# A two-layer recurrent block: the turned probabilities' low part, the transposes and the down products move to later places in the unit

### What does this kernel compute?

```python
scores = jnp.einsum('bhqd,bhkd->bhqk', q, k) * scale
attn = jax.nn.softmax(scores, axis=-1)
out = jnp.einsum('bhqk,bhkd->bhqd', attn, v)
...
def expert_step(acc, ws):
    gw, uw, dw, ce = ws
    out = jax.nn.silu(x @ gw) * (x @ uw) @ dw
    return (acc + ce[:, None].astype(out.dtype) * out, None)
moe_out, _ = jax.lax.scan(expert_step, jnp.zeros_like(x), (gate_w, up_w, down_w, combine.T))
shared = jax.nn.silu(x @ s_gate_w + s_gate_b) * (x @ s_up_w + s_up_b) @ s_down_w + s_down_b
return (moe_out + shared).reshape(b, s, h)
```

### What does the change do?

- On PE the transposes of unit n-1 move from between the two halves of a slot's items to behind both, just ahead of the values of unit n-2.
- On ACT the high part of the turned probabilities is written at the start of the slot after next (unit n-2 in slot n, ahead of the exponentials), where it was unit n-1 in the middle of slot n.
- On DVE the low part of unit n-2 is written in slot n right behind the maximum; it was the low part of unit n-1, ahead of the second half of the items.
- The pieces come in the order G(K), D0(K-2), U(K), D1(K-2); they came as G(K), U(K), D0(K-1), D1(K-1). The expert activations `hid` have three buffers, where they had two.
- The gating and the sum of the output of a step are placed from the slot in which its down products end (`MERGE_AT`).

```diff
@@ -920,7 +920,7 @@
 
     N = BATCH * H1
     L = MT * NSTEP
-    NJ, NPS, NSTK, NGU, ND, NCB = 3, 1, 3, 3, 3, 3
+    NJ, NPS, NSTK, NGU, ND, NCB, NHID = 3, 1, 3, 3, 3, 3, 3
     SLOTS = range(-H1, N + 5)
     T, Q, V, S_, P_, LOG, CMB, GU, DH = 4, 12, 12, 4, 12, 20, 4, 12, 6
     COST = {"T": T, "Q0": Q, "Q1": Q, "V": V, "P0": P_, "P1": P_, "L": LOG, "C": CMB, "G": GU, "U": GU, "D0": DH, "D1": DH}
@@ -947,8 +947,7 @@
     def cost(job):
         return COST[job[0]] if job[0] in COST else S_
 
-    PIECES = [x for K in range(L) for x in (("G", K), ("U", K), ("D0", K - 1), ("D1", K - 1)) if x[1] >= 0]
-    PIECES += [("D0", L - 1), ("D1", L - 1)]
+    PIECES = [x for K in range(L + 2) for x in (("G", K), ("D0", K - 2), ("U", K), ("D1", K - 2)) if x[1] >= 0 and not (K >= L and x[1] == K)]
     ITEMS, left, credit = {}, list(PIECES), 0.0
     for n in SLOTS:
         ITEMS[n] = attn_jobs(n)
@@ -963,6 +962,7 @@
     U_AT = {n: [K for K in range(L) if AT["U", K] == n] for n in SLOTS}
     HID_AT = {n: [K for K in range(L) if AT["U", K] + 1 == n] for n in SLOTS}
     SUM_AT = {AT["D1", MT * (s + 1) - 1] + 1: s for s in range(NSTEP)}
+    MERGE_AT = {max(n + 2, 2 * H1 * (s + 1) + 6) + 2 * i: (s, i) for n, s in SUM_AT.items() for i in range(4)}
 
     def halves(n):
         k = (len(ITEMS[n]) + 1) // 2
@@ -1012,7 +1012,7 @@
         nb, sm, ri = (n_.sb(s, [P, 3, 2]) for s in ("nb", "sm", "ri"))
         gt, ga = n_.sb("gt", [P, 2, STEP]), n_.sb("ga", [P, 2, STEP])
         gz = n_.sb("gz", [P, STEP])
-        hid = n_.sb("hid", [P, 2, 2, STEP], F32R)
+        hid = n_.sb("hid", [P, NHID, 2, STEP], F32R)
         wgu, wd = n_.sb("wgu", [P, NGU, 2, 512], F32R), n_.sb("wd", [P, ND, 2, D], F32R)
         cb = n_.sb("cb", [P, NCB, STEP])
         lg, eq, oh, oh2 = (n_.sb(s, [P, TT, E]) for s in ("lg", "eq", "oh", "oh2"))
@@ -1173,7 +1173,7 @@
 
                 def hid_lo(K):
                     pool.wait_ge(S["hid_hi"], K + 1)
-                    pool.tensor_tensor(hid[:, K % 2, 1, :], ga[:, K % 2, :], hid[:, K % 2, 0, :], ALU.subtract).then_inc(S["hid_lo"], 1)
+                    pool.tensor_tensor(hid[:, K % NHID, 1, :], ga[:, K % 2, :], hid[:, K % NHID, 0, :], ALU.subtract).then_inc(S["hid_lo"], 1)
 
                 def gate_out(s, i):
                     yy = y[:, i, :].rearrange("p (t d) -> p t d", t=2)
@@ -1195,7 +1195,6 @@
                 pool.memset(vp[:, :, :, :].bitcast(F32), 0.0).then_inc(S["vp_zeroed"], 1)
                 for n in SLOTS:
                     b, u = divmod(n, H1)
-                    s, r = divmod(n - 2 * H1, 2 * H1)
                     if b + 1 < BATCH:
                         if u in (3, 4, 5):
                             root_rms(b + 1, u - 3)
@@ -1209,8 +1208,9 @@
                         spread(b, 3)
                     if u == 15 and 0 <= b + 1 and b + 3 < BATCH:
                         pow_x(b + 3)
-                    if 0 <= s < NSTEP - 1 and r in (6, 8, 10, 12):
-                        (gate_out if r in (6, 10) else merge)(s, (r - 6) // 4)
+                    if n in MERGE_AT and MERGE_AT[n][0] < NSTEP - 1:
+                        s, i = MERGE_AT[n]
+                        (merge if i % 2 else gate_out)(s, i // 2)
                     if 0 <= n + 1 < N:
                         normalise(n + 1)
                     for K in HID_AT[n]:
@@ -1314,9 +1314,9 @@
                         wait_free(act, ("U", K))
                     else:
                         act.wait_ge(S["cmul"], routed_before(K) + 1)
-                    if K >= 2:
-                        act.wait_ge(S["down_done"], 2 * (K - 2) + 2)
-                    act.activation(hid[:, K % 2, 0, :], ga[:, K % 2, :], ACT.Copy).then_inc(S["hid_hi"], 1)
+                    if K >= NHID:
+                        act.wait_ge(S["down_done"], 2 * (K - NHID) + 2)
+                    act.activation(hid[:, K % NHID, 0, :], ga[:, K % 2, :], ACT.Copy).then_inc(S["hid_hi"], 1)
 
                 def y_tanh(s):
                     for i in range(2):
@@ -1328,6 +1328,8 @@
                     b, u = divmod(n, H1)
                     s, r = divmod(n + 12, 2 * H1)
                     first, second = halves(n)
+                    if 0 <= n - 2 < N:
+                        turn_hi(n - 2)
                     if b + 1 < BATCH:
                         if u in (8, 11):
                             k_hi(b + 1, (u - 8) // 3)
@@ -1344,8 +1346,6 @@
                         job_out(item)
                     for K in HID_AT[n]:
                         hid_hi(K)
-                    if 0 <= n - 1 < N:
-                        turn_hi(n - 1)
                     for item in second:
                         job_out(item)
                     if n in SUM_AT:
@@ -1524,6 +1524,9 @@
                         dve.wait_ge(S["score_full"], n + 2)
                         dve.tensor_reduce(nb[:, (n + 1) % 3, :], PS[(n + 1) % NPS][:, :].rearrange("p (t k) -> p t k", t=2), AX.X,
                                           ALU.max, negate=True).then_inc(S["max_ready"], 1)
+                    if 0 <= n - 2 < N:
+                        dve.wait_ge(S["turn_hi"], n - 1)
+                        dve.tensor_tensor(pt[:, n % 2, 1, :], PT[:, :], pt[:, n % 2, 0, :], ALU.subtract).then_inc(S["turn_free"], 1)
                     if n in SUM_AT:
                         y_sum(SUM_AT[n])
                     if n - 1 in SUM_AT:
@@ -1549,9 +1552,6 @@
                     if 0 <= n + 1 < N:
                         dve.wait_ge(S["exp_ready"], n + 2)
                         dve.reciprocal(ri[:, (n + 1) % 3, :], sm[:, (n + 1) % 3, :]).then_inc(S["sum_inv"], 1)
-                    if 0 <= n - 1 < N:
-                        dve.wait_ge(S["turn_hi"], n)
-                        dve.tensor_tensor(pt[:, (n - 1) % 2, 1, :], PT[:, :], pt[:, (n - 1) % 2, 0, :], ALU.subtract).then_inc(S["turn_free"], 1)
                     for item in second:
                         job_out(item)
                 if SLOTS[-1] in SUM_AT:
@@ -1572,7 +1572,7 @@
                         for tt in (2 * half, 2 * half + 1):
 
                             o = Y[half][:, (tt % 2) * D:(tt % 2 + 1) * D]
-                            hh, hl = (hid[:, m % 2, q, tt * P:(tt + 1) * P] for q in range(2))
+                            hh, hl = (hid[:, m % NHID, q, tt * P:(tt + 1) * P] for q in range(2))
                             pe.matmul(o, hh, wh, start=(k == 0 and tt % 2 == 0), stop=False, skip_group_check=True)
                             pe.matmul(o, hh, wl, start=False, stop=False, skip_group_check=True)
                             i = pe.matmul(o, hl, wh, start=False, stop=(k == MT - 1), skip_group_check=True)
@@ -1681,10 +1681,10 @@
                         scores(n + 1)
                     for item in first:
                         do_item(item)
+                    for item in second:
+                        do_item(item)
                     if 0 <= n - 1 < N:
                         turn(n - 1)
-                    for item in second:
-                        do_item(item)
                     if 0 <= n - 2 < N:
                         values(n - 2)
 
```

### What did one profiled run look like?

How to read it: one execution, slowest core, us unless ns; L and a number is a source line. 1 busy time by engine, 2 the same in 40 slices (tenths; PEclk the granted TensorE clock), 3 DMA queues, 4 the chain that set the end, 5 groups by cost and what they waited for, 6 DMA issues and landing times. The chain is left out here.

```text
span 1548.4 us, 25705 instructions
## 1 busy us (share of the span) xinstructions
PE 1390.1 (90%) x8880; PEld 1234.8 (80%) x8880; DVE 928.1 (60%) x1794; ACT 821.1 (53%) x2167; POOL 776.7 (50%) x760
## 2 busy tenths in 40 slices
PE   2599999999999999999985995899888899988896
PEld 1489988999988999988984884778777878877786
DVE  6356566565566566565653445667666676666554
ACT  2144455544555444554442552566766677666663
POOL 4244354443453444443420465576567557665855
PEclk9799999999999999999997998999999999999999
DMA  6432334332344323323206581332323223231341
GB/s 247 129 94 52 86 92 133 91 86 55 103 118 110 85 75 80 106 79 96 53 17 198 194 310 55 111 117 81 97 85 114 82 89 110 83 128 58 122 133 46
DMA packets 82832, 162.55 MB, mean 105 GB/s; under 512 B 16304, under 2 KB 27376, under 8 KB 79632
## 3 DMA queue, kind: packets, MB, share of 16 engines
q1 hardware_dynamic: 82704, 160.91, 34.1%
HBM read 101.54 MB, written 17.37 MB: 77 GB/s over the span
## 5 line engine op out<-in xcount | busy, mean ns | idle before, releaser
L404 POOL TENSOR_TENSOR a_pr<-a_pr,a_ri 128x512 f32<-128x512 f32 x128 | 133.4, 1042 | 321.2 <-DVE a_ri L524 321.2
L439 ACT ACTIVATE a_pr<-a_score,a_nb 128x256 f32<-128x256 f32 x256 | 119.1, 470 | 276.6 <-DVE a_nb L516 276.6
L1165 POOL TENSOR_TENSOR l_pr<-l_pr,l_ri 128x512 f32<-128x512 f32 x128 | 134.0, 1047 | 166.6 <-DVE l_ri L1551 162.0
L1296 ACT ACTIVATE l_pr<-l_score,l_nb 128x256 f32<-128x256 f32 x256 | 119.2, 471 | 160.2 <-DVE l_nb L1525 160.2
L55 PE MATMUL a_job<-a_xs,s_wh 128*128 128x512 f32 x384 | 156.5, 408 | 12.4 <-DVE x L478 12.4
L56 PE MATMUL a_job<-a_xs,s_wh 128*128 128x512 f32 x384 | 152.7, 398 | 0.0
L57 PE MATMUL a_job<-a_xs,s_wl 128*128 128x512 f32 x384 | 152.0, 396 | 0.0
L516 DVE TENSOR_REDUCE a_nb<-a_score 128x2 f32<-128x512 f32 x128 | 88.5, 692 | 95.4 <-PE a_score L581 93.2
L1554 DVE TENSOR_TENSOR l_pt<-l_turn,l_pt 128x512 fp32r<-128x512 f32 x128 | 87.8, 686 | 85.3 <-ACT l_pt L1304 85.3
L1658 PE MATMUL l_turn<-s_ident,l_pr 128*128 128x128 f32 x512 | 79.2, 277 | 30.3 <-DVE l_pt L1554 25.8
L529 DVE TENSOR_TENSOR a_pt<-a_turn,a_pt 128x512 fp32r<-128x512 f32 x128 | 87.5, 684 | 24.5 <-ACT a_pt L447 24.5
(11 more groups left out here) (236 smaller groups left out, 4808.2 us busy)
## 6 DMA issues: line engine op xcount, KB each, us to landing
l_wgu<-wgu_scratch SPq DMA_DIRECT2D x56, 512.0 KB, 3.3
a_sk<-a_rotk SPq DMA_DIRECT2D x384, 64.0 KB, 2.0
a_xs<-xn_scratch SPq DMA_DIRECT2D x16, 1024.0 KB, 5.6
a_sq<-a_rotq SPq DMA_DIRECT2D x256, 64.0 KB, 2.0
l_wd<-wd_scratch SPq DMA_DIRECT2D x56, 256.0 KB, 2.7
a_raw<-in_w SPq DMA_DIRECT2D x30, 256.0 KB, 2.9
wgu_scratch<-f_split SPq DMA_DIRECT2D x14, 512.0 KB, 4.8
f_praw<-in_moe_w SPq DMA_DIRECT2D x14, 384.0 KB, 5.8
```

The source lines that it names most:

```text
L404: pool.tensor_tensor(e, e, ri[:, n % 2, :].unsqueeze(2).broadcast_to([P, 2, SEQ]), ALU.mult)\
L439: i = act.activation(pr[:, n % 2, t, :], PS[n % 2][:, t * SEQ:(t + 1) * SEQ], ACT.Exp, bias=nb[:, n % 2, t:t + 1], accum_out=sm[:, n % 2, ...
L1165: pool.tensor_tensor(e, e, ri[:, n % 3, :].unsqueeze(2).broadcast_to([P, 2, SEQ]), ALU.mult)\
L1296: i = act.activation(pr[:, n % 3, t, :], PS[n % NPS][:, t * SEQ:(t + 1) * SEQ], ACT.Exp, bias=nb[:, n % 3, t:t + 1], accum_out=sm[:, n % 3 ...
```

### What were the times without the change?

| | before |
|---|---|
| median of 3 runs | 1552.21 us |
| the profiled execution's own time | 1549.97 us |
| its span | 1548.4 us |
| PE busy over the span | 1390.1 us (90%) |
| DVE busy | 928.1 us (60%) |
| ACT busy | 821.1 us (53%) |
| POOL busy | 776.7 us (50%) |
| mean granted PE clock | 0.976 |

### What was predicted before the run?

It took a DVE-ACT loop to set the slot's length, with PE nearly the bound once broken: PE waits of 25.0, 11.0 and 3 us, together 39, less 8, net 31, so 1552 - 31 = 1521 us, between 1503 and 1542.

### Did it help?

The changed kernel takes 1502.28 us (median of 4 runs, 1496.49 to 1505.44) against 1550.53 us before (4 runs, 1547.7 to 1553.33).

What follows compares the result with a forecast made beforehand.

Steps and rivals of the forecast that it cites:

- the loop: Joint stage: a loop between DVE and ACT (maximum, exponentials, `pt` hi, `pt` lo) sets a slot's length; no engine is full.
- PE would be nearly the bound: Joint stage after the change: PE is nearly the bound, so PE's waits are counted as the gain.
- the sign: Whole kernel: the change makes it faster, given a chance of 0.88.
- the size of the sum: PE's waits: 25.0 us for `pt` lo, 11.0 for `hid` lo, 3 for exponentials, together 39; less 8, net 31 us.
- the 8 us: Given back: only one gate piece between a step's first down product and its bank-freeing sum; last tiles drain later.
- the 28 us: Attention side: the part of the 39 us in PE's waits for `pt` lo (25.0) and the exponentials (3).
- 11 less 8: Pieces' side: 11.0 us of PE's wait for `hid` lo goes, 8 us come back.
- The ceiling: Joint stage: PE idles some 23 us in 200 us; the net 31 us gain fits under that.
- The way to the other side: ACT stands at `pt` hi, delaying exponentials and splits; 0.1 us in each of 128 slots, 1565 us; slower: chance 0.06.
- The rival: ACT at `pt` hi waits for PE's last transpose of the slot before; 1565 us; slower: chance 0.06.

### Why was the prediction wrong?

**The main cause, and the mechanism.** The kernel became 48 us faster (1550.53 to 1502.28 us) since the slots of the joint stage were set by a loop between DVE and ACT, and now are set for the most part by PE. In the loop, DVE took the maximum, ACT the exponentials, its items and the high part of the turned probabilities (`pt` hi), and DVE the low part (`pt` lo), all before the next maximum. With the attention side of the change alone (splits at the head of a later slot, transposes at the slot's end) and the pieces as before, the kernel took 1512.67 us, which is 36 of the 48 us. With the change made in full, ACT's wait for the maximum fell from 160.2 to 83.0 us, DVE's wait for `pt` hi from 85.3 to 9.8 us, and PE idles 6.2 us in 200 instead of 22.9. In the chain that ended last DVE's and ACT's shares fell from 13% and 11% to 7% and 2%, and PE's rose from 7% to 21%. PE's share alone would prove little: a kernel at 1559.56 us, all of the change but with the transposes left in the middle of the slot, has 21% too. The prediction had the loop, that it would break, that PE would be nearly the bound, and the sign right. The Trainium skill, in "Perfetto Trace Analysis", section "Optimization Strategies", advises to optimise the engines that block the critical path when the matmul engine waits for them; the trace agrees in part. The loop through DVE and ACT was the one to break, but that kernel, which has DVE and ACT in their new order and PE's transposes in their old place, was 10 us slower than before (1559.56 against 1549.15 us), so PE's own order belonged to the path.

**The step that failed: the size of the sum.** The prediction added up three waits of PE in the kernel before, 25.0 us for `pt` lo, 11.0 for the low part of the expert activations (`hid` lo) and 3 of the 10.3 for the exponentials, 39 us, and gave 8 back, 31 us in all. The step that failed is to take PE's waits as the whole gain: PE's recorded busy time, a term put at nothing, fell by 16 us, and the 8 us were not lost. The measured side by side:

- The waits. From 900 us to the end, the wait for `pt` lo fell by 12.3 us (25.8 to 13.5), where all of it was to go, the wait for `hid` lo by 13.1 (14.8 to 1.7) and the wait for the exponentials by 8.7 (10.3 to 1.6), where 3 was assumed: 34.1 us together for the 39 of the sum.
- The busy time. From the first to the last score product (us; length; busy PE, PEld, DVE, ACT, POOL; PEclk; DMA share; GB/s), before and after:

```profile
990.53:1522.39 531.86, 476.03 (x3175) 420.07 (x3173) 351.77 (x738) 358.69 (x1058) 343.17 (x419) 0.99 0.32 101
986.60:1468.21 481.61, 459.97 (x3175) 415.46 (x3173) 350.62 (x736) 360.00 (x1055) 339.88 (x418) 0.99 0.36 111
```

  Of the 50.3 us that this stretch became shorter, PE's idle time gave 34.2 (55.8 to 21.6) and its busy time 16.1, which no wait showed, for the same number of products at the same mean granted clock. With the attention side alone the stretch was 490.4 us, with 463.9 us busy and 26.4 us idle: idle time fell by 29.4 us, near the 28 us that the sum had for this side, and busy time by 12.1.
- Where the busy time went. A product of 128x512 is recorded with 0.40 us but the next starts 0.23 us behind it (start, us, what; kernel before):

```profile
1304.12 0.40 PE L56 MATMUL l_job<-l_xs,l_wgu 128*128 128x512 f32 x1
1304.35 0.40 PE L57 MATMUL l_job<-l_xs,l_wgu 128*128 128x512 f32 x1
```

  So in a row of products 0.17 us of each record lies under the next one, and each pause lays that much open as "busy". In the stretch PE paused 90 times before and 39 times after; 51 pauses fewer at 0.17 us are 8.7 us by this estimate, about half of the 16.1. The rest was not isolated; pauses shorter than 0.17 us, which show as no idle time at all, are one candidate. The products that can stand behind a wait became shorter in the records, the first of each three down products from 312 to 296 ns on average and the first of each three gate and up products from 428 to 408 ns, while the second and third stayed within 2 ns. The Trainium skill, in "TensorE: Matmul & The Clock Gate", section "Single matmul latency", puts the drain of a single bf16 matmul at about 175 ns on top of its streaming time. The trace's 0.17 us, on fp32r products, is near it, but the profile models the ends of matmuls, so this is no measurement of the drain.
- The 8 us that were to be given back did not come. The first down product of a step does have only a gate piece between it and the sum that frees its bank, but PE waits 2.6 us for that sum, against 1.7 us before, and from the last score product to the end it takes 26.6 us, against 26.0.
- The two sides of the change can't be added up from their waits in the kernel before. The pieces' side, 11 less 8, or 3 us in the sum, was worth 10 to 12 us on top of the attention side. Made alone it was worth nothing (1549.07 against 1549.15 us): PE's wait for `hid` lo went, and its wait for `pt` lo rose from 25.8 to 47.3 us. The second is paid out only once the loop is broken.

**The ceiling was not a firm one.** The prediction took the 23 us of idle PE time in 200 us as what the change could at most win there. The gain stayed under it: of the slot's 4.19 us it won 0.40 us, or 9.5%, while PE was idle for 10.5% of the units' stretch. But PE still idles for 4.5% of it; the rest of the gain came out of PE's "busy" time, so idle time is not a strict bound.

**The way to the other side.** The rival was that ACT would stand at `pt` hi until the last transpose of the slot before. It does, for 27.4 us in 32 waits, yet it also still waits for the maximum, 83.0 us in 107 waits instead of the 160.2 us over the same stretch before, and PE waits only 1.6 us for the exponentials. So the wait for the transposes costs little there. That the danger was real elsewhere, the two kernels that moved only one half of the pair showed: with the transposes in the middle of the slot and the splits at the head the kernel took 1559.56 us, and with the transposes at the end and the splits in the middle 1744.4 us. Splits and transposes had to move together. The chains of these two kernels put it down to the one PSUM bank for turned probabilities: where little of a slot's work lies between the low part that frees it and the transposes that fill it, the two close a loop through PE. A kernel with a second bank was not run.

### What carries over to other kernels?

In a software pipeline over engines that each work in program order, look for the loop that closes over one unit: list who makes a result and who needs it, and count how much of the unit's work lies between. Give each hand-over of a single buffer the longest way round; half of such a move can be worse than none (with the splits a unit later, but in the middle of the slot, the kernel was 12.7% slower than before; with them at its head and all else alike, 3.1% faster). And don't add up the waits of the engine that you hope will be the bound: here removing a wait that is not in the loop moved it elsewhere (0 us), the same removal after the loop was broken paid in full (10.4 us for 11.5 us of wait), and a part of the stalls hid in busy time.

### What did the runs show of the hardware?

PE's busy time, as the profile records it, is not a constant of the work: for the same 8880 products it was 1390.1 us before and 1371.4 us after, at nearly the same mean granted clock (0.976 and 0.979). In the kernel with the splits in the middle of the slot, 990 to 1715 us held 520.25 us of busy PE, against 459.93 us from 990 to 1470 us in the changed kernel. There the clock was lower too: the mean granted clock over the span was 0.949, and near 1305 us PE came out of a pause of 2.45 us (a row of the timeline with the pause in brackets, then two windows of the same kernel, columns as in the windows above):

```profile
1304.84 1.07 PE L1658 MATMUL l_turn<-s_ident,l_pr 128*128 128x128 f32 x4 [2.45 <-DVE l_pt L1554]
```

```profile
1299.00:1304.00 5.00, 3.39 (x28) 3.15 (x28) 3.26 (x12) 2.22 (x7) 0.68 (x3) 1.00 0.01 3
...
1304.80:1307.00 2.20, 2.16 (x11) 2.19 (x12) 0.00 (x0) 0.19 (x1) 0.49 (x2) 0.51 0.00 0
```

From 1304.80 to 1307.00 us the granted clock is 0.51, so PE stands at the lower of its two levels, 1.2 GHz, right behind the pause; from 1299.00 to 1304.00 us, with the first part of the pause in it, it was 1.00. Four transposes take 1.07 us there, where the changed kernel has four in 0.60 us near 1283 us. From the first to the last score product that kernel takes 726.0 us, 244.4 us more than the changed one: 183.8 us of it are idle time of PE (205.4 against 21.6) and 60.6 us busy time. How the lower clock and the pauses divide the busy part was not isolated.
